# A centring product moved between two groups of transposes, and a copy moved ahead of a sum

**Trace summary.** How to read it: one execution, slowest core, us unless ns; L and a number is a source line. 1 busy time by engine, 2 the same in 40 slices (tenths; PEclk the granted TensorE clock), 3 DMA queues, 4 the chain that set the end, 5 groups by cost and what they waited for, 6 DMA issues and landing times.

```text
span 164.3 us, 2445 instructions; the slowest of 8 cores (163.5 to 164.3 us)
## 1 busy us (share of the span) xinstructions
PE 159.5 (97%) x802; PEld 130.5 (79%) x802; DVE 111.6 (68%) x225; ACT 107.2 (65%) x231; POOL 68.4 (42%) x69
## 2 busy tenths in 40 slices
PE   7999999999999999999999999999999999999990
PEld 6878888888888888888676655678789889999990
DVE  2289689986759668989999999889982133120343
ACT  5569799999788888656599999905761123200241
POOL 5160699969999998977700000231220000000000
PEclk9999999999999999999999999999999999999999
DMA  3779624120306000000000000000000000000003
GB/s 56 251 178 283 225 64 131 66 64 25 102 16 181 2 0 0 0 6 0 0 0 0 0 0 0 4 2 0 0 0 4 0 0 0 4 0 0 0 24 108
DMA packets 4044, 7.38 MB, mean 45 GB/s; under 512 B 448, under 2 KB 1216, under 8 KB 3904
## 3 DMA queue, kind: packets, MB, share of 16 engines
q1 hardware_dynamic: 3888, 7.15, 15.3%
q10 hardware_dynamic: 144, 0.07, 0.1%
HBM read 6.69 MB, written 0.52 MB: 44 GB/s over the span
## 4 chain that ended last, share of the span: by engine, by line
PE 97%; DVE 1%; ACT 0%; issue 0%
PE banks L1076 50%; PE banks L1141 8%; PE banks L1142 8%; PE banks L1145 8%; PE banks L1258 6%; PE banks L1102 3%; PE banks L1107 3%; PE banks L1267 2%; PE banks L1304 1%; PE banks L1196 1%; PE banks L1306 1%; PE banks L1310 1%; PE banks L1090 1%; PE banks L1158 1%; PE banks L1283 1%; PE banks L1096 1%
## 5 line engine op out<-in xcount | busy, mean ns | idle before, releaser
L1141 PE MATMUL banks<-Ah_hi,X_hi 128*128 128x512 f32 x56 | 21.8, 390 | 0.0
L1142 PE MATMUL banks<-Ah_lo,X_hi 128*128 128x512 f32 x56 | 21.8, 390 | 0.0
L815 DVE TENSOR_TENSOR ag_lo<-ag,ag_hi 128x512 fp32r<-128x512 f32 x15 | 17.6, 1175 | 4.6 <-ACT ag_hi L526 3.6
L389 POOL TENSOR_TENSOR X_lo<-X_ring,X_hi 128x512 fp32r<-128x512 f32 x12 | 17.8, 1484 | 6.4 <-DVE ag_lo L815 6.3
L819 DVE BATCH_NORM_STATS2 st<-zT 128x6 f32<-128x512 f32 x28 | 19.1, 682 | 0.2 <-ACT zT L533 0.2
L627 ACT ACTIVATE zT<-zT,small 128x1024 f32<-128x1024 f32 (+1 forms) x18 | 18.5, 1086 | 0.4 <-DVE small L881 0.4
L533 ACT ACTIVATE zT<-banks 128x512 f32<-128x512 f32 x32 | 17.5, 594 | 0.6 <-DVE st L829 0.5
L811 DVE TENSOR_TENSOR ag<-banks,dinv_row 128x512 f32<-128x512 f32 x16 | 11.0, 687 | 7.1 <-PE banks L1145 6.5
L1036 DVE TENSOR_TENSOR V_lo<-banks,V_hi 128x256 fp32r<-128x256 f32 x12 | 4.7, 423 | 15.6 <-ACT V_hi L701 15.6
L1145 PE MATMUL banks<-Ah_hi,X_lo 128*128 128x512 f32 x56 | 15.0, 389 | 0.0
L701 ACT ACTIVATE V_hi<-banks 128x256 fp32r<-128x256 f32 x12 | 4.4, 384 | 16.1 <-PE banks L1076 16.1
(11 more groups left out here) (216 smaller groups left out, 428.1 us busy)
## 6 DMA issues: line engine op xcount, KB each, us to landing
X_ring<-x SPq DMA_DIRECT2D x14, 256.0 KB, 3.0
A_T<-adj_t SPq DMA_DIRECT2D x4, 256.0 KB, 5.4
A_n<-adj SPq DMA_DIRECT2D x1, 1024.0 KB, 8.1
X_own<-x SPq DMA_DIRECT2D x2, 256.0 KB, 4.1
out<-y_out SPq DMA_DIRECT2D x3, 128.0 KB, 1.8
raw<-weights SPq DMA_DIRECT2D x1, 320.0 KB, 4.4
vec<-vectors SPq DMA_DIRECT2D x1, 73.5 KB, 1.9
out<-y_out SPq DMA_DIRECT2D x1, 64.0 KB, 1.6
```

The costliest lines, as they stand in the source:

```text
L389: pool.tensor_tensor(X_lo[:, b % 2], x_tile(b), X_hi[:, b % 2].bitcast(F32), ALU.subtract).wait_op(X_hi_ready, b, GE).then_inc(X_split, 1)
L815: dve.tensor_tensor(ag_lo[:, b % 2], ag_32[:, b % 2], ag_hi[:, b % 2].bitcast(F32), ALU.subtract).wait_op(ag_hi_ready, b + 1, GE).then_inc ...
L1141: pe.matmul(bank[b % 2], X_hi[:, b % 2, k], Ah_hi[:, t], start=t == 0, stop=False)
L1142: pe.matmul(bank[b % 2], X_hi[:, b % 2, k], Ah_lo[:, t], start=False, stop=False)
```

**Starting point.**

| what | before |
|---|---|
| median time of 3 runs | 165.76 us (165.75 to 165.84) |
| time of the profiled execution | 165.93 us |
| its span, slowest core (core 1) | 164.3 us |
| spans of all cores | 163.5 to 164.3 us |
| PE busy | 159.5 us, 97% of the span |
| DVE busy | 111.6 us, 68% |
| ACT busy | 107.2 us, 65% |
| POOL busy | 68.4 us, 42% |
| chain that ended last | PE 97%, DVE 1% |
| granted TensorE clock, core means | 0.995 to 1.000 |

**Task.**

```python
A_norm = A + eye(n)
deg = sum(A_norm, axis=0) + sum(A_norm, axis=1) - diagonal(A_norm)
dinv = rsqrt(deg)
A_hat = A_norm * dinv[:, None] * dinv[None, :]
agg = einsum('nm,bmd->bnd', A_hat, features)
h = relu(batchnorm(agg @ W1.T + b1, g1, be1))
out = batchnorm(h @ W2.T + b2, g2, be2)
# x1 = layernorm(x + out); second network on x1:
h = x1 @ fc_in_w.T + fc_in_b
w_eff = w * clip(d, 0, 1) @ w.T
for _ in range(8):                      # dt = 1/8
    f = sigmoid(alpha)[:, None] * 0.5 * (adj @ h - h) + h @ w_eff - h + x1
    h = h + dt * f
# result: layernorm(x1 + h)
```

**Change tried.**

`g_mul(0)` moves from behind the spread of c_n to between the second and third quarter's transposes. It now waits for R_ready 3, which the copy of powers 3 and 4 sets. The two idle products after the second quarter, the one after the third, and one of the two after `r_power(1)` are gone. On VectorE that copy, `r_powers(2)`, stands ahead of the first row sum and not behind it.

```diff
-            row_sums(0)
             r_powers(2)
-            for part in range(1, T):
+            for part in range(T):
                 n = row_sums(part)
...
                 if n == 0:
                     pe.wait_ge(center_ready, 1)
+                    pe.wait_ge(R_ready, 3)
                     pe.matmul(dst, R_pow[:, 0], R_pow[:, a:z]...
...
             r_power(0)
             wake_clock(2)
             r_power(1)
-            wake_clock(2)
+            wake_clock(1)
             pe.wait_ge(id_ready, 1)
             for t in range(T):
                 pe.wait_ge(adj_t_in[t], 16)
                 transposed(bank[A_TR_BANKS[t]], A_T[:, t])
                 if t == 0:
                     r_power(2)
-                elif t < T - 1:
-                    wake_clock(T - 1 - t)
+                elif t == 1:
+                    g_mul(0)
             r_power(3)
             pe.wait_ge(c_ready, 1)
             spread(bank[3], c_n).then_inc(c_row_mm, 1)
-            g_mul(0)
             pe.wait_ge(dinv_ready, 1)
             spread(bank[5], dinv).then_inc(dinv_row_mm, 1)
             aggregate_first_two()
```

**After the run.** The edit hardly moved the run time (+0.20%).

| what | before | after |
|---|---|---|
| median time of 13 runs each | 165.76 us (165.48 to 166.11) | 166.15 us (165.97 to 166.32) |
| ratio | 1 | 1.0020, 95% interval 1.0013 to 1.0027 |
| time of the profiled execution | 165.93 us | 166.23 us |
| its span, slowest core | 164.3 us (core 1) | 164.7 us (core 7) |

The change makes the kernel slower by 0.39 us by the medians, 0.33 us by the ratio. The interval, 0.13 to 0.27% slower, leaves zero out and lies on both sides of 0.2%.

A forecast was written before the change was run, and what follows sets the result against it. The start of aggregation was taken to bound the kernel, with VectorE's path becoming its limit: TensorE's 0.86 us is spent waiting, and the sum is +0.17 us, less what faster early transposes give back: 165.9 us, range 165.55 to 166.25.

The forecast's parts named there:

- A shift in the start of aggregation reaches the end whole: First aggregation to the kernel's end: TensorE is busy for 97% of the span, so a shift arrives almost whole.
- VectorE's path is only 0.24 us from being the limit, and becomes it: Before aggregation: VectorE's first Ah_hi tile ends at 12.09 us, against aggregation's start at 12.33; the change lengthens that path.
- The 0.86 us taken out of the queue in front of dinv: TensorE's queue ahead of dinv: moving the centring product takes out 0.86 us, which is then spent waiting.
- The copy is ready earlier, as the product that it reads is done at 7.7 us: R's copy on VectorE: its product done at 7.7 us instead of 8.02, the 0.41 us copy ending near 8.16.
- The product issues from 8.2 to 9.06: Centring product on TensorE: waits for R's copy, issues 8.2 to 9.06 us; third quarter's transposes follow, complete at 9.66.
- The sums end at 11.08, being 0.72 us apart: VectorE's third and fourth sums: run from 9.70 to 11.08 us instead of ending at 10.71, 0.37 us later.
- Ah_hi takes 0.66 us, and aggregation starts at 12.50: First scaled tile on VectorE: 0.66 us long, ends near 12.46; aggregation starts about 12.50 us instead of 12.33.
- The way to slower: Wait ahead of the centring product, about 0.3 us: slow TensorE longer, fourth sum later, 166.3 us; slower by over 0.2%: 0.20.
- TensorE kept at its slow rate by the wait: Ahead of the centring product: a wait of about 0.3 us keeps TensorE at its slow rate for longer.
- the fourth sum another 0.3 us late: VectorE's last row sum: another 0.3 us late in the slower case, in which the kernel takes 166.3 us.

**Why the prediction held, and which of its terms were too small.**

The main cause: the moved centring product waits for VectorE's copy of R's powers 3 and 4, and while TensorE stands there the third and fourth quarters' transposes stand behind it; VectorE needs these for its last two sums, and so dinv and the first scaled tile come later. With the product left in its new place, but reading constants so that it needs no wait, aggregation started at 12.17 us instead of 12.65 on a core with the same start. By the ratio of the runs the kernel went from 0.20% above the one before to 0.13% below it (by the medians 0.07%: 165.74 us, where the kernel before took 165.85 in that comparison). With the product put back behind the spread of c_n the kernel took 165.64 us, also 0.13% below by the ratio.

The prediction was 165.9 us in a range of 165.55 to 166.25; 166.15 us was measured. The steps below use two rows of VectorE in the kernel before, core 1: the third quarter's sum, and the instruction that makes dinv.

```profile
9.37 0.69 DVE L770 TENSOR_REDUCE small<-banks 128x4 f32<-128x512 f32 x1
...
11.22 0.18 DVE L781 RECIPROCAL small<-small 128x4 f32<-128x4 f32 x1 [0.27 <-ACT small L503]
```

Step by step:

- **A shift in the start of aggregation reaches the end whole.** This held: in six kernels profiled (before, changed, and four variants of the changed one) the span less the start of aggregation was 151.97 to 152.06 us on the cores compared, while that start moved between 12.16 and 12.84.
- **VectorE's path is only 0.24 us from being the limit, and becomes it.** This held: after the change TensorE sits idle for 0.42 us ahead of the spread of dinv, where it had come to dinv 0.58 us after it was ready (11.98 against 11.22 + 0.18 = 11.40). The 0.86 us taken out of the queue in front of dinv gained nothing.
- **The copy is ready earlier, as the product that it reads is done at 7.7 us.** This missed by 0.2 us: the product ended at 7.84 and the copy started at 7.95, not 7.75. The idle product taken away was 0.43 us long, but without it more of the first transposes fall into TensorE's slow stretch: the four took 0.85 us from their start to the next product's, where they had taken 0.65. Less than half came back: with that idle product put back, aggregation was 0.19 us later (12.84 against 12.65).
- **The product issues from 8.2 to 9.06.** This was too early by the 0.2 us above and by two small terms: from the end of the copy (7.95 + 0.42 = 8.37) to the product's start it took 0.15 us, where I had put 0.04, and from there to the following transposes 0.94 us, where in the kernel before it was 0.86. The third quarter's transposes started at 9.46 instead of 9.06.
- **The sums end at 11.08, being 0.72 us apart.** They ended at 11.38, since the third began at 10.09 and not 9.70. The 0.72 us was misread from a row of three sums that looked unbroken. In it the third quarter's sum waited: the second began at 8.56, and at VectorE's own pace the third would have begun at 9.16, but it began when the third quarter's transposes (8.73 + 0.60 = 9.33) were done, at 9.37. That pace is 0.60 us, seen with the product moved back, where four sums in a row took 2.47 us. This error of 0.09 us for the last two sums (1.29 us against 1.38) made the miss smaller.
- **Ah_hi takes 0.66 us, and aggregation starts at 12.50.** The tile took 0.50 us and ended at 12.60, not 12.46; aggregation started at 12.65. These 0.16 us also made the miss smaller. The increase of the start was 0.32 us and not 0.17.

So the mechanism and the limit that it meets were as forecast, and the size was about half of what was measured: +0.17 against +0.32 at the start of aggregation, +0.33 in time by the ratio. There was luck in it as well. The terms in TensorE's queue were too small by 0.40 us together (the third quarter's transposes at 9.46 instead of 9.06), and two terms of VectorE that were too large, the pace of the sums and the length of the tile, hid 0.25 us of that. The measured slowdown, 0.20% with an interval of 0.13 to 0.27%, lies on the edge between "no change" and "slower", so the chances of 0.65 for "within 0.2%" and 0.20 for "slower" leaned further to "no change" than the outcome does.

The way to slower that I gave had two parts. TensorE kept at its slow rate by the wait is not what happened: in the profiles with the wait the transposes behind it ran at the fast rate (eight of them 1.04 us, as without the wait). Putting an idle product back made the kernel slower still: 166.44 us, 0.31% above the kernel before, where the change was 0.20% above. The other part, the fourth sum another 0.3 us late, did come (11.38 instead of 11.08), by the terms above and not by the slow rate.

The copy's place on VectorE is no cause either: with the first sum back ahead of it the kernel took 166.30 us, 0.21% above the kernel before.

**What to carry to other kernels.**

A product that is to fill the place of idle products costs little only if it can start at once. Here the idle products needed no input, and the product put in their place waited for another engine, with work behind it in the queue that feeds the critical path. The wait cost 0.48 us and the product's length about 0.15 us. Before moving work forward in a queue, look up when its input is ready in the trace, and ask which engine waits for what stands behind it. And a row of the timeline that merges several operations can hide waits between them: its mean is not the engine's pace.

**What the runs showed of the hardware.**

TensorE's first products run at about half the later rate although the granted clock reads 1.00 in that stretch of the profile. In the changed kernel one idle product of 512 columns took 0.77 us at 5.79 and in the kernel before two took 1.20 us at 5.78, so they follow each other by 0.43 us, as at the 1.2 GHz level. At 8.21 and 9.08 in the kernel before two took 0.68 us and one took 0.46, which is 0.22 us from one to the next, and the aggregation's products of 512 columns start 0.23 us apart. The Trainium skill, page "TensorE: Matmul & The Clock Gate", section "Wait — 56ns, not 53.3ns?", gives 426.7 ns at the low level and 215.7 ns at the high one for this size; the trace agrees at the low level and lies a few per cent above at the high one. The stretch from 1 to 5 us of the kernel before (busy time of PE, PEld, DVE, ACT and POOL, then the granted clock, the DMA share and GB/s):

```profile
1.00:5.00 4.00, 3.90 (x10) 3.28 (x11) 0.91 (x8) 2.98 (x4) 1.90 (x6) 1.00 0.43 87
```

The rate does not rise at the same time on every core, and that has a part in which core is slowest. In the changed kernel the first transposes start at 6.35 us on core 0 and at 6.36 on core 7. On core 0 the four took 0.45 us to the next product and aggregation started at 12.21; on core 7 they took 0.85 us and aggregation started at 12.65.

```profile
6.35 0.61 PE L1196 MATMUL banks<-ident,A_T 128*128 128x128 f32 x4
6.80 0.60 PE L1089 MATMUL banks<-R_pow 128*128 128x256 f32 x2
```

Removing one idle product ahead of the transposes gave 0.19 us, less than half of its 0.43: on the cores compared, more of what follows it then runs in the slow stretch (the four transposes took 0.85 us instead of 0.65).

The first Ah_hi tile took 0.66 us on VectorE before and 0.50 after, the same operation on the same shape. Over all eight cores it took 0.65 to 0.94 us before and 0.50 to 0.61 after. What shortened it was not tested; on the slowest core it starts 0.67 us later in the changed kernel.
